# Decoder layer on eight cores: first halves of two tiles' products issued together, weight casts in six pieces, new instruction orders

## The chip, the cores and the metric

The kernel runs on 8 cores of one Trainium2 chip. Each core takes 4 of the 32 sequences (four tiles, t = 0 to 3, of 128 tokens by 256 features) and a copy of all weights; the cores do not talk to each other. The time is that of the slowest core, in microseconds (us). Engines: PE is TensorE, ACT is ScalarE, DVE is VectorE, POOL is GpSimd; SP is the queue that issues nearly all the transfers.

## The reference, cut to what matters

```python
x = layernorm(x + self_attention(x, w_qkv, w_proj))         # 16 heads of 16; q, k rms-normalised;
                                                            # y -= (y . v/|v|) v/|v| before w_proj
x = layernorm(x + block_attention(x, ctx, Wq, bq, Wk, bk, Wv, bv))   # softmax inside blocks of 8 tokens
wg, wu, wd = (w.astype(float32) / 127 for w in (w_gate, w_up, w_down))   # int32 weights
h = silu(x @ wg.T) * (x @ wu.T)
out = layernorm(x + h @ wd.T)
```

## The kernel before, in words

Every engine runs one list of calls, written out by hand in its block, and waits on semaphores inside each call. Nothing is scheduled at run time: an engine that waits holds up all that stands behind it in its own list. There are 16 DMA engines, served by the ring of SP (queue q1 in the profile) and the ring of ACT (q10). ACT issues the first weight halves, SP all the rest.

The 256 features are two halves, c = 0 and c = 1, that add up in PSUM. `qkv_half(t, c)` multiplies half c of tile t, first by the query and key columns (512 wide, it needs `wqk<c>`), then by the value columns (256 wide, it needs `wv<c>`). A tile's results are released only by its second half: `qk_done` lets ACT take squares, `v_done` lets it copy values. Then, for each tile: DVE sums the squares, ACT makes log and exponential (`log_mean`, `exp_root`), DVE finishes the root (`newton`) and scales q and k (`normalise`), PE turns them (`turn_qk`), ACT copies them out (`copy_even`, `copy_odd`, `copy_keys`), PE makes the scores, ACT the exponentials (`exps`), PE the weighted values. `keys` and `values` project the context; after them SP spreads k and v by small transfers. Then come the part taken off along v (`along_unit`, `dots`, POOL's `along`, `take_off`, POOL's `share`), the projection (`proj`), the first residual and layernorm (`residual1` to `norm1`, with POOL's `deviation` for the root), the block attention (`cross_query`, `cross_scores`, `block_max`, `below_max`, `block_exp`, `turn_p`, `copy_p`, `cross_values`, `block_sums`, `block_mean`), a second layernorm, and the feed-forward part (`gate_up`, `down`) with a third.

The integer weights are loaded over their own places and cast to float by POOL: one `weights_float` call for each matrix, 1536 columns each. `gate_up(0, 0)` waits for two of these casts, `down(0, 0)` for three. The orders around them, as they stand before:

```python
load_x(0); load_qkv_weights(1); load_x(1); load_x(2); ...            # SP
qkv_first(0); qkv_second(0); v(1); v(2); v(3); qk(1); turn_qk(0); keys(0); keys(1); ...   # PE
weights_float(pool, 0); value_unit(pool, 0); along(pool, 0); share(pool, 0); ...          # POOL
```

Of the kernel before, what the change touches and what calls it, by code (L numbers as in the profile page):

```python
# [14 lines left out]
C = D // P  # L15
# [37 lines left out]
def decoder_layer(nc, x_feat, x_rows, ctx_feat, w_qkv, w_proj, w_q, w_kv, b_q, b_kv, w_gate, w_up, w_down, out):  # L53
# [29 lines left out]
    with ctx:  # L83
# [130 lines left out]

        def weights_float(eng, n):
            name, raw, w = (("gate", igate, wgate), ("up", iup, wup), ("down", idown, wdown))[n]
            eng.wait_ge(sem(f"raw_{name}"), 16)
            eng.tensor_copy(w[:, :, :], raw[:, :, :]).then_inc(sem("w_float"), 1)  # L218

        @block.sync  # L220
        def _(sp):
            def load_x(t):
                sp.dma_start(x_in[:, t, :, :].rearrange("p c t -> p (c t)"), x_feat[t, :, :]).then_inc(sem(f"x_in{t}"), 16)
# [44 lines left out]

            load_x(0)
            load_qkv_weights(1)  # L270
            load_x(1)
            load_x(2)
# [19 lines left out]
        def _(act):  # L292
# [133 lines left out]
            square(0)  # L426
            square_values(0)
            log_mean(0)
            copy_values(0)
            exp_root(0)  # L430
            square_values(1)
            square_values(2)
            copy_keys(0)
            square(1)
            copy_values(1)
            copy_odd(0)
            copy_values(2)
            copy_even(0)
            copy_values(3)
            square_values(3)  # L440
            log_mean(1)
            exp_root(1)
            square(2)
            key_feat(0)
            log_mean(2)
            exps(0, 0)
            copy_odd(1)
            exps(0, 1)
            exp_root(2)
            copy_even(1)  # L450
            copy_keys(1)
            copy_strips(0)
            exps(1, 0)
            copy_odd(2)
            exps(1, 1)
            copy_even(2)
            square(3)
            copy_keys(2)
            log_mean(3)
# [15 lines left out]
            x1_feat(1)  # L475
            y_feat(2)
            query_feat(1)
            block_exp(0)
            y_feat(3)
            copy_p(0)  # L480
            block_exp(1)
# [5 lines left out]
            block_exp(2)  # L487
            x2_high(0)
            block_exp(3)
            copy_p(2)  # L490
            x2_high(1)
            copy_p(3)
            silus()
            gate(0, 0)
            hidden_high(0, 0)
            gate(0, 1)
            x2_high(2)
            x2_high(3)
            hidden_high(0, 1)
            gate(0, 2)  # L500
            hidden_high(0, 2)
# [8 lines left out]
        def _(pool):  # L510
# [37 lines left out]
            for n in range(2):  # L548
                clear_values(n)
            weights_float(pool, 0)  # L550
            value_unit(pool, 0)
            along(pool, 0)
            share(pool, 0)
            value_unit(pool, 1)
            along(pool, 1)
            deviation(1, 0)
            share(pool, 1)
            value_unit(pool, 2)
            weights_float(pool, 1)
            along(pool, 2)  # L560
# [4 lines left out]
            share(pool, 3)  # L565
            deviation(1, 2)
            deviation(1, 3)
            add_attended(pool, 0)
# [9 lines left out]
            hidden_low(pool, 0, 2)  # L578
            weights_float(pool, 2)
            hidden_low(pool, 1, 0)  # L580
# [8 lines left out]
        def _(dve):  # L589
# [100 lines left out]
            def norm1(t):  # L690
                scale_by(1, t, x1_tok, "x1_done")
# [46 lines left out]
            def norm2(t):  # L738
                scale_by(2, t, x2_tok, "x2_done")
# [31 lines left out]
            parities()  # L771
            sum_squares(0)
            sum_values(0)
            newton(0)
            normalise(0)
            sum_values(1)
            sum_squares(1)
            sum_values(2)
            sum_values(3)
            newton(1)  # L780
            normalise(1)
            key_feat(1)
            sum_squares(2)
            value_rows(0)
            newton(2)
# [3 lines left out]
            along_unit(0)  # L789
            dots(0)  # L790
            take_off(0)
            denominators(0)
            sum_squares(3)
            newton(3)
            normalise(3)
            along_unit(1)
            dots(1)
            residual1(0)
            statistics1(0)
            denominators(1)  # L800
            spread1(0)
# [3 lines left out]
            dots(2)  # L805
            denominators(2)
            residual1(1)
            statistics1(1)
            spread1(1)
            take_off(2)  # L810
            norm1(1)
            block_max(0)
            along_unit(3)
            dots(3)
            below_max(0)
            denominators(3)
# [3 lines left out]
            spread1(2)  # L820
            block_max(1)
            norm1(2)
            below_max(1)
            residual1(3)
# [3 lines left out]
            block_mean(0)  # L828
            norm1(3)
            statistics2(0)  # L830
            spread2(0)
            block_sums(1)
            block_mean(1)
            block_max(2)
            norm2(0)
            statistics2(1)
            below_max(2)
            spread2(1)
# [41 lines left out]
        def _(pe):  # L880
# [177 lines left out]
            def gate_up(p, d):  # L1058
# [4 lines left out]
                if k == 0:  # L1063
                    pe.wait_ge(sem("w_float"), 2)
                if k < 2:
# [29 lines left out]
            qkv_first(0)  # L1095
            qkv_second(0)
            v(1)
            v(2)
            v(3)
            qk(1)  # L1100
            turn_qk(0)
            keys(0)
            keys(1)
            qk(2)
            turn_qk(1)
            scores(0)
            values(0)
# [3 lines left out]
            scores(1)  # L1111
            turn_y(0)
            turn_qk(2)
            qk(3)
            weighted_values(1, 0)
# [16 lines left out]
            cross_scores(0)  # L1132
            turn_x1(1)
            turn_y(3)
            turn_left(2)
            cross_query(1)
            proj(2)
            cross_scores(1)
            turn_left(3)
            turn_p(0)  # L1140
            proj(3)
            turn_x1(2)
            cross_values(0)
            turn_p(1)
# [68 lines left out]
```

## Time and profile before

| what | value |
|---|---|
| device time, median of 3 runs | 82.77 us (82.58 to 82.86) |
| the profiled execution's own time | 82.93 us |
| its span (slowest core, core 0) | 81.2 us, the cores 79.7 to 81.2 |
| busy: PE, DVE, ACT, POOL | 71.3, 51.7, 41.5, 36.3 us |
| moved by DMA | 7.63 MB in 7129 packets |
| chain that ended last | PE 61%, DVE 11%, DMA 8%, ACT 7% of the span |

The time is the span and 1.7 us around it. The share of PE is high, but what matters is where PE waits: up to 7.4 us for the first weights, and in short stretches later. The four lists of calls are coupled, so a row in the wrong place on ACT, DVE or POOL is only felt if PE, or the chain to PE, is waiting for it.

### The profile page before, as it was taken

The numbers are of one execution on the slowest core, as the hardware profiler recorded it, in microseconds if no ns is written. First come the engines' busy times: TensorE is split into PE (matmuls) and PEld (weight loads), VectorE is DVE, ScalarE is ACT, GpSimd is POOL, SyncE is SP. The second block draws the span as 40 slices with busy tenths as digits, with TensorE's granted clock in tenths as the row PEclk, the third lists the DMA queues.
The fourth block names the chain that finished last, engine by engine and source line by source line (L and its number), as shares of the span: only waits on it lengthen the run. The fifth ranks groups of instructions, "written<-read, shape, count | busy, mean of one in ns | idle before, by whom it ended". The sixth has DMA issues, their size and how long they took to land.

```text
span 81.2 us, 2098 instructions; the slowest of 8 cores (79.7 to 81.2 us)
## 1 busy us (share of the span) xinstructions
PE 71.3 (88%) x809; PEld 54.3 (67%) x809; DVE 51.7 (64%) x133; ACT 41.5 (51%) x87; POOL 36.3 (45%) x59
## 2 busy tenths in 40 slices
PE   4983999999999999899999999867999999999600
PEld 1323685446777756779786787635999999999500
DVE  3870263467179456956789989975387633378970
ACT  1400460954972988949745465347806853840000
POOL 5999000000073161388636235420083659888530
PEclk9999999999999999999999999996599999999995
DMA  0999987899998522321100000000000000000104
GB/s 0 242 145 273 261 242 61 274 299 329 349 325 236 158 60 57 57 44 29 24 8 0 0 8 4 0 0 0 8 0 0 0 8 0 0 0 0 65 34 160
DMA packets 7129, 7.63 MB, mean 94 GB/s; under 512 B 3408, under 2 KB 5840, under 8 KB 7120
## 3 DMA queue, kind: packets, MB, share of 16 engines
q1 hardware_dynamic: 6832, 7.12, 32.7%
q10 hardware_dynamic: 288, 0.39, 2.3%
q8 instruction: 6, 0.10, 0.5%
q14 instruction: 3, 0.02, 0.3%
HBM read 5.90 MB, written 0.52 MB: 79 GB/s over the span
## 4 chain that ended last, share of the span: by engine, by line
PE 61%; DVE 11%; DMA 8%; ACT 7%; issue 5%; POOL 3%; POOLq 1%; ACTq 1%
PE ps L1075 14%; DMA wqkv<-in_w_qkv 8%; PE ps L989 4%; PE ps L982 4%; PE ps L906 4%; PE ps L935 4%; PE ps L1009 4%; ACT e L355 4%; PE ps L1087 4%; PE ps L912 3%; PE ps L1046 3%; PE ps L953 3%; DVE x_tok L675 2%; POOL rstd L513 2%; PE ps L1036 2%
## 5 line engine op out<-in xcount | busy, mean ns | idle before, releaser
L513 POOL TENSOR_TENSOR rstd<-ve,minus_half 128x1 f32<-128x1 f32 x12 | 6.9, 576 | 9.1 <-DVE ve L671 9.1
L206 POOL TENSOR_TENSOR hid_lo<-hid,hid_hi 128x512 fp32r<-128x512 f32 x6 | 7.7, 1298 | 3.2 <-ACT hid_hi L421 3.2
L355 ACT ACTIVATE e<-ps 128x1024 f32<-128x1024 f32 x8 | 8.0, 1026 | 0.5 <-PE ps L935 0.5
L218 POOL CAST wgate<-igate 128x1536 fp32r<-128x1536 int32 x1 | 1.5, 1466 | 14.4 <-DMA igate<-in_w_gate 14.4
L751 DVE SCALAR_TENSOR_TENSOR hid<-ps,silu 128x512 f32<-128x512 f32 x6 | 4.2, 692 | 5.5 <-ACT silu L416 4.2
L606 DVE TENSOR_REDUCE sums<-squares 128x32 f32<-128x512 f32 x4 | 2.7, 686 | 7.2 <-ACT squares L307 7.2
L675 DVE TENSOR_SCALAR x_tok<-x_tok,mv,rstd 128x256 f32<-128x256 f32 x12 | 5.8, 489 | 1.2 <-POOL rstd L513 1.0
L307 ACT ACTIVATE squares<-ps 128x512 f32<-128x512 f32 x4 | 2.4, 596 | 8.0 <-PE ps L884 6.0
L1075 PE MATMUL ps<-x_hi,wgate 128*128 128x256 f32 x24 | 6.2, 293 | 0.0
L1075 PE MATMUL ps<-x_lo,wgate 128*128 128x256 f32 x24 | 5.9, 279 | 0.0
L1075 PE MATMUL ps<-x_hi,wup 128*128 128x256 f32 x24 | 5.9, 280 | 0.0
L1075 PE MATMUL ps<-x_lo,wup 128*128 128x256 f32 x24 | 5.9, 279 | 0.0
L1087 PE MATMUL ps<-wdown,hid_hi 128*128 128x256 f32 x24 | 5.8, 283 | 0.0
L1087 PE MATMUL ps<-wdown,hid_lo 128*128 128x256 f32 x24 | 5.7, 280 | 0.0
L906 PE MATMUL ps<-wqkv,x_in 128*128 128x512 f32 x12 | 5.6, 592 | 0.0
L416 ACT ACTIVATE silu<-ps 128x512 f32<-128x512 f32 x6 | 3.6, 595 | 3.8 <-PE ps L1075 3.8
L186 POOL TENSOR_TENSOR y_along<-v_one,y_dot 128x256 f32<-128x256 f32 x4 | 2.5, 621 | 6.6 <-DVE y_dot L655 6.6
L665 DVE BATCH_NORM_STATS2 st<-x_tok 128x6 f32<-128x256 f32 x12 | 5.1, 426 | 0.3
L200 POOL TENSOR_TENSOR x_tok<-o_tok,x_tok 128x256 f32<-128x256 f32 x4 | 2.9, 732 | 5.2 <-DVE o_tok L726 5.1
L421 ACT ACTIVATE hid_hi<-hid 128x512 fp32r<-128x512 f32 x6 | 3.8, 631 | 2.8 <-DVE hid L751 2.8
L1075 PEld LDWEIGHTS ps<-x_hi,wgate 128*128 128x128 f32 x24 | 4.6, 191 | 0.2 <-issue 0.2
L1093 PE MATMUL ps<-warm 128*128 128x512 f16 x9 | 3.6, 582 | 1.1 <-DVE warm L593 1.1
(112 smaller groups left out, 193.2 us busy)
## 6 DMA issues: line engine op xcount, KB each, us to landing
igate<-in_w_gate SPq DMA_DIRECT2D x1, 768.0 KB, 9.8
iup<-in_w_up SPq DMA_DIRECT2D x1, 768.0 KB, 11.5
idown<-in_w_down SPq DMA_DIRECT2D x1, 768.0 KB, 13.8
v_spread<-v_rows SPq DMA_DIRECT2D x16, 34.0 KB, 2.0
x_in<-in_x_feat SPq DMA_DIRECT2D x4, 128.0 KB, 6.3
wxkv<-in_w_kv SPq DMA_DIRECT2D x1, 512.0 KB, 8.0
ctx_in<-in_ctx_feat SPq DMA_DIRECT2D x4, 128.0 KB, 6.9
x_tok<-in_x_rows SPq DMA_DIRECT2D x4, 128.0 KB, 7.5
```

Of the source, the lines that this page charges most:

```text
L206: eng.tensor_tensor(hid_lo[:, k, :, :, :].rearrange("p j t k -> p (j t k)"), hid[:, k % 2, :], f32(hid_hi[:, k, :, :, :].rearrange("p j t ...
L355: act.activation(e[:, t % 2, c, :, :], ps[:, 0:ROWS, c * D:(c + 1) * D], ACT.Exp, scale=SCORE_SCALE / 4)\
L416: act.activation(silu[:, k % 2, :], ps[:, GATE_BANK[k % 2], :], ACT.Silu, scale=DEQUANT).then_inc(sem("silu"), 1)
L421: act.activation(hid_hi[:, k, :, :, :].rearrange("p j t k -> p (j t k)"), hid[:, k % 2, :], ACT.Copy)\
L513: pool.tensor_tensor(rstd[n - 1][:, t:t + 1], ve[n - 1][:, t:t + 1], minus_half[:, :], ALU.pow).then_inc(sem(f"rstd{n}"), 1)
L665: dve.bn_stats(st[n - 1][:, t, :], src).then_inc(sem(f"st{n}"), 1)
L675: dve.tensor_scalar(x[:, t, :], x[:, t, :], mv[n - 1][:, t, 0:1], rstd[n - 1][:, t:t + 1], ALU.subtract, ALU.mult)\
L751: dve.scalar_tensor_tensor(hid[:, k % 2, :], ps[:, UP_BANK[k % 2], :], DEQUANT * DEQUANT, silu[:, k % 2, :], ALU.mult, ALU.mult).then_inc( ...
L906: i = pe.matmul(ps[:, QK_BANK[t], :], x_in[:, t, c, :], wqkv[:, c, 0:2 * D], start=c == 0, stop=c == C - 1)
L1075: i = pe.matmul(ps[:, bank, j * D:(j + 1) * D], w[:, c, units], x[:, p, c, :, :].rearrange("p t k -> p (t k)"), start=first, stop=last)
L1087: i = pe.matmul(ps[:, DOWN_BANK[t], 0:D], h[:, k, j, t % 2, :], wdown[:, 2 * d + j, :], start=first, stop=last)
L1093: pe.matmul(ps[:, WARM_BANK, 0:WARM_COLS], warm[:, :], warm[:, :].unsqueeze(1).to_broadcast([P, WARM_COLS // P, P]), start=True, stop=True)
```

## The change

It does five things. SP loads x of tile 1 ahead of the second weight half. PE runs the first halves of tiles 0 and 1, then the second halves of both; with them the separate `v(1)` and `qk(1)` are gone. Each cast of 1536 columns becomes two of 768, and POOL makes them at other places. The waits that count casts ask for 4 and 6 in place of 2 and 3. The lists of ACT, DVE and PE are put in another order in several places. The calls and their sizes are the same otherwise.

```diff
-        def weights_float(eng, n):
-            name, raw, w = (("gate", igate, wgate), ("up", iup, wup), ("down", idown, wdown))[n]
+        def weights_float(eng, n, half):
+            name, raw, w, parts = (("gate", igate, wgate, C), ("up", iup, wup, C), ("down", idown, wdown, 2 * UNITS))[n]
+            some = slice(half * parts // 2, (half + 1) * parts // 2)
             eng.wait_ge(sem(f"raw_{name}"), 16)
-            eng.tensor_copy(w[:, :, :], raw[:, :, :]).then_inc(sem("w_float"), 1)
+            eng.tensor_copy(w[:, some, :], raw[:, some, :]).then_inc(sem("w_float"), 1)
...
             load_x(0)
+            load_x(1)
             load_qkv_weights(1)
-            load_x(1)
...
-                    pe.wait_ge(sem("w_float"), 2)
+                    pe.wait_ge(sem("w_float"), 4)
...
-                    pe.wait_ge(sem("w_float"), 3)
+                    pe.wait_ge(sem("w_float"), 6)
```

The start of PE's list, before. L884 and L888 are the query/key and the value product of a half, L912 is `v`, L906 is `qk`, L920 is `turn_qk`, L982 is `keys`.

```order
3 L884 MATMUL ps<-wqkv,x_in 128x512 [waits wqk0,x_in0]
4 L888 MATMUL ps<-wqkv,x_in 128x256 [waits wv0]
5 L884 MATMUL ps<-wqkv,x_in 128x512 [waits wqk1]
6 L888 MATMUL ps<-wqkv,x_in 128x256 [waits wv1]
7 L912 MATMUL ps<-wqkv,x_in 128x256 [waits x_in1]
9 L912 MATMUL ps<-wqkv,x_in 128x256 [waits x_in2]
11 L912 MATMUL ps<-wqkv,x_in 128x256 [waits x_in3]
13 L906 MATMUL ps<-wqkv,x_in 128x512 [waits x_in1]
15 L920 MATMUL ps<-identf,qk_n 128x128 [waits qk_n,ident]
17 L982 MATMUL ps<-ctx_in,wxkv 128x512 [waits ctx_in,wxkv]
```

The same place now; L888, L892, L916, L924, L986 and L939 are the two products of a half, `v`, `turn_qk`, `keys` and `scores`.

```order
3 L888 MATMUL ps<-wqkv,x_in 128x512 [waits wqk0,x_in0]
4 L892 MATMUL ps<-wqkv,x_in 128x256 [waits wv0]
5 L888 MATMUL ps<-wqkv,x_in 128x512 [waits wqk0,x_in1]
6 L892 MATMUL ps<-wqkv,x_in 128x256 [waits wv0]
7 L888 MATMUL ps<-wqkv,x_in 128x512 [waits wqk1]
8 L892 MATMUL ps<-wqkv,x_in 128x256 [waits wv1]
9 L888 MATMUL ps<-wqkv,x_in 128x512 [waits wqk1]
10 L892 MATMUL ps<-wqkv,x_in 128x256 [waits wv1]
11 L916 MATMUL ps<-wqkv,x_in 128x256 [waits x_in2]
15 L986 MATMUL ps<-ctx_in,wxkv 128x512 [waits ctx_in,wxkv]
17 L924 MATMUL ps<-identf,qk_n 128x128 [waits qk_n,ident]
20 L939 MATMUL ps<-q_m,k_t 128x256 [waits q_even,k_out,q_odd,v_squares,v_out]
```

Tile 1's first half stands ahead of tile 0's second, half of `keys` ahead of the first turn, and `scores(0)` ahead of `turn_qk(1)` and `qk(2)`.

POOL's list from the casts on, before (L212 `value_unit`, L186 `along`, L194 `share`, L513 `deviation`, L218 the casts):

```order
24 L218 CAST wgate<-igate 128x1536
25 L212 TENSOR_TENSOR v_unit<-v_one,v_inv 128x256
26 L186 TENSOR_TENSOR y_along<-v_one,y_dot 128x256
27 L194 TENSOR_TENSOR y_tok<-y_left,y_den 128x256
28 L212 TENSOR_TENSOR v_unit<-v_one,v_inv 128x256
29 L186 TENSOR_TENSOR y_along<-v_one,y_dot 128x256
```

And now (L219 the casts):

```order
24 L212 TENSOR_TENSOR v_unit<-v_one,v_inv 128x256
25 L186 TENSOR_TENSOR y_along<-v_one,y_dot 128x256
26 L219 CAST wgate<-igate 128x768
27 L194 TENSOR_TENSOR y_tok<-y_left,y_den 128x256
28 L212 TENSOR_TENSOR v_unit<-v_one,v_inv 128x256
29 L219 CAST wgate<-igate 128x768
30 L219 CAST wup<-iup 128x768 x2
31 L186 TENSOR_TENSOR y_along<-v_one,y_dot 128x256
```

One half cast now stands between `along(0)` and `share(0)`, three between `value_unit(1)` and `along(1)`. The two of wdown stand behind `deviation(1, 2)`.

DVE's list at the first layernorm of tiles 2 and 3, before (L707 `block_max`, L714 `below_max`, L642 `along_unit`, L675 a norm, L681 `residual1`):

```order
56 L707 TENSOR_REDUCE s_max<-ps 128x16
57 L642 TENSOR_TENSOR y_prod<-ps,v_unit 128x256
58 L655 TENSOR_REDUCE y_dot<-y_prod 128x16
59 L714 TENSOR_TENSOR s_sub<-ps,s_max 128x512
...
66 L707 TENSOR_REDUCE s_max<-ps 128x16
67 L675 TENSOR_SCALAR x_tok<-x_tok,mv_101,rstd_107 128x256
68 L714 TENSOR_TENSOR s_sub<-ps,s_max 128x512
69 L681 TENSOR_TENSOR x_tok<-ps,x_tok 128x256
```

And now (L711, L718, L646, L679, L685):

```order
56 L711 TENSOR_REDUCE s_max<-ps 128x16
57 L718 TENSOR_TENSOR s_sub<-ps,s_max 128x512
58 L646 TENSOR_TENSOR y_prod<-ps,v_unit 128x256
59 L659 TENSOR_REDUCE y_dot<-y_prod 128x16
...
66 L711 TENSOR_REDUCE s_max<-ps 128x16
67 L718 TENSOR_TENSOR s_sub<-ps,s_max 128x512
68 L679 TENSOR_SCALAR x_tok<-x_tok,mv_101,rstd_107 128x256
69 L685 TENSOR_TENSOR x_tok<-ps,x_tok 128x256
```

`below_max` moved ahead of `along_unit(3)` for tile 0 and ahead of `norm1(2)` for tile 1. On PE, in the same stretch, `turn_left(2)` now stands ahead of `turn_y(3)`, `turn_p(0)` ahead of `cross_scores(1)`, and `cross_values(0)` ahead of `proj(3)`.

## Rows read from the trace of the kernel before

**Rows 1.** Spans and mean granted TensorE clock by core.

```profile
core 0: 81.2 us, clock 0.967
core 1: 80.1 us, clock 0.988
```

**Rows 2.** Chain that ended last, core 0 (start us, us, what), its first 25 us.

```profile
1.22 6.11 DMA wqkv<-in_w_qkv
...
7.37 0.70 PE ps L888 x2
8.07 0.86 PE ps L884 x2
8.93 0.43 PE ps L888 x2
...
14.11 3.44 PE ps L982 x8
...
20.77 3.65 PE ps L989 x16
24.42 1.01 PE ps L953 x32
```

**Rows 3.** DMA issues (KB each, us to landing), the last row for 6.5 to 7.0 us.

```profile
wqkv<-in_w_qkv SPq DMA_DIRECT2D x1, 256.0 KB, 5.8
wqkv<-in_w_qkv ACTq DMA_DIRECT2D x1, 128.0 KB, 6.1
...
ctx_in<-in_ctx_feat SPq DMA_DIRECT2D x1, 128.0 KB, 6.5
```

**Rows 4.** DMA queues from 3.0 to 3.5 us: packets, MB, share.

```profile
q10 hardware_dynamic: 64, 0.13, 69.3%
q1 hardware_dynamic: 59, 0.06, 32.0%
```

**Rows 5.** Windows of core 0: busy PE, PEld, DVE, ACT, POOL, clock, DMA, GB/s.

```profile
4.00:5.50 1.50, 1.50 (x5) 0.45 (x3) 1.46 (x3) 0.00 (x0) 1.50 (x3) 1.00 0.95 133
5.50:8.00 2.50, 0.82 (x4) 0.58 (x4) 0.05 (x1) 0.00 (x0) 2.50 (x2) 1.00 1.01 251
...
56.00:58.00 2.00, 2.00 (x52) 1.67 (x54) 0.56 (x2) 1.53 (x4) 0.00 (x0) 0.50 0.03 8
```

**Rows 6.** The last of these windows on core 1.

```profile
56.00:58.00 2.00, 1.92 (x70) 1.49 (x69) 1.34 (x4) 1.98 (x4) 0.20 (x1) 1.00 0.04 8
```

**Rows 7.** Timeline of ACT from 14 us: start, us, line, operation.

```profile
14.42 0.59 ACT L307 ACTIVATE squares<-ps 128x512 f32<-128x512 f32 x1
14.90 0.39 ACT L311 ACTIVATE v_one<-ps 128x256 f32<-128x256 f32 x1
15.16 0.49 ACT L348 ACTIVATE q_m<-ps,parity 128x256 f32<-128x256 f32 x1
15.52 0.41 ACT L311 ACTIVATE v_one<-ps 128x256 f32<-128x256 f32 x1
```

**Rows 8.** Timeline of POOL and DVE, where both work on SBUF.

```profile
22.58 1.47 POOL L218 CAST wgate<-igate 128x1536 fp32r<-128x1536 int32 x1 [14.39 <-DMA igate<-in_w_gate]
23.41 0.68 DVE L612 TENSOR_TENSOR root_sq<-root 128x32 f32<-128x32 f32 x1
...
35.27 0.62 POOL L194 TENSOR_TENSOR y_tok<-y_left,y_den 128x256 f32<-128x256 f32 x1
35.34 0.70 DVE L675 TENSOR_SCALAR x_tok<-x_tok,mv,rstd 128x256 f32<-128x256 f32 x1 [0.34 <-POOL rstd L513]
35.85 0.67 POOL L212 TENSOR_TENSOR v_unit<-v_one,v_inv 128x256 f32<-128x256 f32 x1
```

**Rows 9.** Chain that ended last, core 0, from 31 to 54 us.

```profile
31.88 1.94 ACT e L355 x2
...
49.67 0.37 PE ps L1000 x2
...
53.48 0.70 DVE s_max L707
```

More of the change, by code:

```diff
@@ L427, in _ @@
             square_values(0)
+            copy_values(0)
+            copy_values(1)
             log_mean(0)
-            copy_values(0)
             exp_root(0)
+            square(1)
+            copy_values(2)
+            copy_values(3)
             square_values(1)
[L432 to L440, printed above, removed]
             log_mean(1)
             exp_root(1)
+            square_values(2)
+            copy_even(0)
+            copy_odd(0)
+            square_values(3)
+            copy_keys(0)
+            key_feat(0)
+            copy_keys(1)
+            exps(0, 0)
             square(2)
-            key_feat(0)
+            exps(0, 1)
+            copy_even(1)
             log_mean(2)
-            exps(0, 0)
             copy_odd(1)
-            exps(0, 1)
             exp_root(2)
-            copy_even(1)
-            copy_keys(1)
             copy_strips(0)
             exps(1, 0)
+            exps(1, 1)
+            square(3)
+            copy_even(2)
+            copy_keys(2)
             copy_odd(2)
[L455 to L458, printed above, removed]
             log_mean(3)
@@ L476, in _ @@
             y_feat(2)
+            block_exp(0)
             query_feat(1)
-            block_exp(0)
+            copy_p(0)
             y_feat(3)
-            copy_p(0)
             block_exp(1)
@@ L488, in _ @@
             x2_high(0)
+            copy_p(2)
             block_exp(3)
-            copy_p(2)
             x2_high(1)
@@ L498, in _ @@
             x2_high(3)
+            hidden_high(0, 0)
+            gate(0, 2)
             hidden_high(0, 1)
-            gate(0, 2)
             hidden_high(0, 2)
@@ L549, in _ @@
                 clear_values(n)
-            weights_float(pool, 0)
             value_unit(pool, 0)
             along(pool, 0)
+            weights_float(pool, 0, 0)
             share(pool, 0)
             value_unit(pool, 1)
+            weights_float(pool, 0, 1)
+            weights_float(pool, 1, 0)
+            weights_float(pool, 1, 1)
             along(pool, 1)
@@ L566, in _ @@
             deviation(1, 2)
+            weights_float(pool, 2, 0)
+            weights_float(pool, 2, 1)
             deviation(1, 3)
@@ L772, in _ @@
             sum_squares(0)
+            newton(0)
             sum_values(0)
-            newton(0)
             normalise(0)
+            sum_squares(1)
             sum_values(1)
-            sum_squares(1)
+            newton(1)
+            normalise(1)
             sum_values(2)
             sum_values(3)
-            newton(1)
-            normalise(1)
             key_feat(1)
+            value_rows(0)
             sum_squares(2)
-            value_rows(0)
             newton(2)
@@ L810, in _ @@
             take_off(2)
+            denominators(2)
             norm1(1)
             block_max(0)
+            below_max(0)
             along_unit(3)
             dots(3)
-            below_max(0)
             denominators(3)
@@ L821, in _ @@
             block_max(1)
+            below_max(1)
             norm1(2)
-            below_max(1)
             residual1(3)
@@ L835, in _ @@
             norm2(0)
+            below_max(2)
             statistics2(1)
-            below_max(2)
             spread2(1)
@@ L1095, in _ @@
             qkv_first(0)
+            qkv_first(1)
             qkv_second(0)
-            v(1)
+            qkv_second(1)
             v(2)
             v(3)
-            qk(1)
+            keys(0)
             turn_qk(0)
-            keys(0)
             keys(1)
+            scores(0)
+            turn_qk(1)
             qk(2)
-            turn_qk(1)
-            scores(0)
             values(0)
@@ L1133, in _ @@
             turn_x1(1)
+            turn_left(2)
             turn_y(3)
-            turn_left(2)
             cross_query(1)
             proj(2)
+            turn_p(0)
             cross_scores(1)
             turn_left(3)
-            turn_p(0)
+            cross_values(0)
             proj(3)
             turn_x1(2)
-            cross_values(0)
             turn_p(1)
```

12 lines of the change are left out of this document (4 added, 8 removed).

## The prediction

> **What bounds the kernel now.** I read the spans by core first. Core 0 takes 81.2 us and core 1 takes 80.1 [rows 1]; the windows tell why: from 56 to 58 us core 0 is granted half the clock (0.50, the 1.2 GHz level), core 1 the full one (1.00, 2.4 GHz) [rows 5, 6]. The same work at that place ends about 1 us apart. Nothing else sets core 0 apart, so I work on its chain and keep this microsecond as a lottery.
>
> Second, the chain that ended last. It begins with a transfer: the value columns of the first weight half, issued by ACT at 1.22 and waited for until 7.33. From 7.37 the chain is PE without a hole up to 24.42 and through the weighted values of tile 0 [rows 2]. So whatever happens on ACT, DVE or POOL in those 17 us costs nothing as long as PE never waits, and the only lever on this stage is the moment at which the value columns of half 0 land. After that the chain alternates between ACT's exponentials, DVE and PE up to 54 us [rows 9], and the feed-forward part is PE alone.
>
> Third, the DMA side of the first 8 us. All 16 engines are busy (0.95 and 1.01 of them) yet move 133 GB/s from 4.0 to 5.5 us and 251 GB/s from 5.5 to 8.0 [rows 5]. The two queues take turns: from 3.0 to 3.5 us q10 (ACT) moved 64 packets and q1 (SP) 59, while the bytes were 0.13 and 0.06 MB [rows 4]. Packets are shared evenly, bytes are not.
>
> **The change, part by part.**
>
> *First halves together.* This looks like more work for PE before the second half lands, but the list of PE still asks for the value product of tile 0 right behind its first product, and that waits for the value columns of half 0. Tile 1's first half stands behind it. PE therefore starts again at the same landing as before. The second half had landed by then: 1.24 + 5.8 = 7.04 us [rows 3], since it is issued at 1.24, right behind x of tile 0. Before, PE wanted it at 8.07 [rows 2] and did not wait. So the pairing removes no wait by itself: 0.
>
> *x of tile 1 ahead of the second half, on SP.* This does act on the landing. Up to the end of the value columns each engine moves 24 KB of q10 (256 + 128 KB over 16). Beside them, packet by packet, q1 moved x of tile 0 (8 KB an engine) and then packets of the second half, 2 KB each as the byte to packet ratio shows on q10's weights [rows 4]. Now 8 of these places hold packets of x of tile 1, 1 KB each. At equal turns q10's 16 packets meet 8 + 8 KB in place of 8 + 16 KB: 8 KB less per engine, 128 KB in all. At 133 to 251 GB/s that would be 0.5 to 1.0 us. But q1 is ahead of q10 when q10 starts, and about half of the gain is given back, since q1's next packets are then 2 KB where they were 1 KB (value columns of half 1). I count 64 to 96 KB at some 250 GB/s: 0.25 to 0.4 us, and take 0.35 us earlier. Bounds: 0.6 us earlier (all 128 KB at 213 GB/s, between the two windows); 0.3 us later, if the engines that finish last are ruled by something else than bytes, for which the low 133 GB/s at full occupancy speaks. The Trainium skill says the same of the turns (DMA: Bandwidth & Descriptors, Queues, rings and completion order: each engine goes round its rings by packet); its packet, however, would be a run of about 9 to 17 descriptors. By that rule the order within q1 would matter in coarser steps, and the landing might not move at all; the even counts of this trace [rows 4] fit single-row turns better.
>
> The second half and its value columns now land later, by about the 128 KB put ahead: 7.04 + 0.5 = 7.5 us and later. PE wants them after four first products: 7.37 + 0.70 + 0.86 + 0.43 = 9.36, less 0.35: about 9.0. No wait.
>
> *Does PE stay fed up to 24.42?* The sum of its products is the same, so only new waits count. A query/key product of a half takes 0.86 us, a value product 0.43, the first one 0.70 [rows 2]. Counted from the same start, 7.37, the last second half ends at 7.37 + 0.70 + 3 x 0.86 + 3 x 0.43 = 11.94.
> - `keys(0)` is due after four more value products, at 13.66, less 0.35: 13.3. Its last context tile is issued at about 6.6 and takes 6.5 us [rows 3]: 13.1. It fits by 0.2; in the old order it was due only at 14.11 [rows 2].
> - `scores(0)` is due after `keys(0)`, a turn and `keys(1)`: 13.66 + 1.72 + 0.44 + 1.72 = 17.54 (`keys` took 3.44 for both [rows 2]). ACT starts a 512 wide copy or square every 0.48 us, a 256 wide one every 0.27, a masked copy of q every 0.36 [rows 7]. Its list waits at `copy_values(1)` for the second value product of tile 1 (11.94), then runs through twelve operations; `copy_keys(0)` ends at 17.36. Margin 0.2, tight but there.
> - The exponentials of tile 0 are done by 22.3, wanted at 24.4. On DVE `value_rows(0)` now stands ahead of `sum_squares(2)` and holds it to 23.4, but `turn_qk(2)` is only wanted at 28.8.
>
> So this stage moves with its start: -0.35.
>
> *24 to 40 us.* ACT's exponentials of tile 2 start at 31.88 [rows 9]. `square(3)` and `turn_qk(2)` were reordered so that ACT no longer idles 0.5 us for the sums, but the scores of tile 2 end only at 31.7 and PE is busy up to there, and `share(0)`, with a half cast ahead of it, is ready at 30.5, 0.2 us later than it was wanted. Both cancel: 0, between -0.1 and +0.3. A half cast costs 1.47 / 2 = 0.74 us [rows 8]. One lies in the gap in which POOL waited for `take_off(0)`. Three run from about 31.1 to 33.4, and `along(1)` starts at 33.5: hidden, with 0.1 to spare. The cast of wup that stood at 36.5 goes, and nobody waited for it.
>
> *40 to 57 us.* `below_max(0)` comes 1 us earlier and `turn_p(0)` ahead of `cross_scores(1)` pushes these scores and `block_max(1)` back by 0.4 and 0.25. Since `norm1(2)` now stands behind `below_max(1)`, it starts at 46.6, not 45.8, so `turn_x1(2)` starts at 47.0 instead of 46.4, with PE idle for 0.3. `cross_values(0)` is already done by then, so `cross_values(1)` ends at 49.4, 0.25 earlier than the 49.67 at which `turn_x1(3)` began [rows 9]. But `norm1(3)` follows `proj(3)`, which moved behind `cross_values(0)`: it ends at 49.7, so `turn_x1(3)` starts at 49.74: +0.07. From there the chain is the old one (`cross_query(3)`, `cross_scores(3)`, `block_max(3)` at 53.48 [rows 9], `norm2(1)`, `turn_p(3)`, `copy_p(3)`). `copy_p(2)` ahead of `block_exp(3)` falls in an idle stretch of ACT and `copy_p(3)` is bound by `turn_p(3)`: 0. The stage costs +0.07.
>
> *Feed-forward.* PE is never idle there; without POOL's cast between `hidden_low(0, 2)` and `hidden_low(1, 0)` the latter starts 0.05 us earlier at most: 0.
>
> Sum: -0.35 + 0.00 + 0.07 = -0.28. On the profiled execution, 82.93 (span 81.2 and 1.7 around it), that is 82.65; it stood 0.16 above the median of 82.77, so the median to expect is 82.5.
>
> **The rivals.**
>
> *A (the start gains nothing).* The landing is ruled by the slow 4.0 to 5.5 us stretch rather than by the bytes ahead. Then 0.00 + 0.07: 82.8. For it: 133 GB/s at 0.95 occupancy [rows 5]. Against it: afterwards the rate follows bytes.
>
> *B (DVE shut out by two casts).* DVE and POOL share a way to SBUF. `root_sq` started at 23.41 during the cast and took 0.68 us, ending with it; `norm1(0)` took 0.70 beside `share(1)`, and ended 0.15 after it although POOL's next operation followed at once [rows 8]. So a blocked operation seems to get its turn between two of POOL's. Now `norm1(2)`, due at 46.6, meets the casts of wdown (45.98 to 46.72 and to 47.46). If it gets its turn at 46.72, nothing is lost. If not, it ends at 47.6, `turn_x1(2)` and `residual1(3)` slip, and `turn_x1(3)` starts at 50.4: +0.7 on the path, in sum +0.35 to +0.4: 83.15. It decides as soon as the second cast starts ahead of DVE's turn. The Trainium skill (SBUF, the section on the two sides, engine ports and DMA ports) calls it an exclusive lock held for a whole instruction, the one that starts first keeping the other out. By that rule alone a chain of casts need not let DVE in; rows 8 show that it was let in once.
>
> *C (the clock step goes).* If the slowest core no longer falls to 0.50 at 56 us, its 1.0 us returns and the next core decides: 0.5 us more gain, 82.0. It fell behind the stretch after 53.48 [rows 9] in which PE waits for `block_max(3)`, `below_max(3)` and `norm2(1)`, and that stretch stays, so I hold it unlikely.
>
> *D (more of the start).* All 128 KB count: 82.2.
>
> **How the numbers follow.** Forecast 50%, A 17%, B and other new waits of that size 17%, C 8%, D 8%. Runs of this kernel can't be told apart below about 0.3%, 0.25 us. The forecast lies near that bound, so I give it 28 of its 50 to faster, 20 to the same, 2 to slower; A 2, 12, 3; B 1, 1, 15; C and D to faster but for 1. Faster 0.46, same 0.34, slower 0.20. The range runs from C, 81.9, to a bit above B, 83.3.
>
> **What would show it.** The first value product starts at about 7.0 instead of 7.37, and the gap from it to the weighted values of tile 0 stays 17.05 us. No wait of PE for `keys` or `scores(0)` over 0.1 us. The casts take 0.74 us each. `norm1(2)` at 46.3 in the new count takes under 0.5 us. `turn_x1(3)` to `gate_up` is as long as before at the same clock. The prediction is wrong if the value columns land later, if PE waits anywhere before 24 us, or if POOL's `along(1)` starts late.

## The result and the profile after

The changed kernel is slower: 1.020 times the kernel before (95% interval 1.016 to 1.024), some 84.4 us against 82.8. A forecast of 82.5 us with 83.3 as its upper end missed it, and on the wrong side. Many executions of both kernels lie near 91 us because the cores of one die, or of both, show a much lower clock, so the ratios are of undisturbed executions alone (three of the changed kernel), and cores are compared that held the full clock. The profiled execution of the changed kernel took 85.61 us: its slowest core, core 7, had its context last and went through one stretch at half clock. Core 1 did not, neither before nor after, so I follow core 1, and name the other cores where they differ.

The spans by core of the changed kernel:

```profile
core 1: 82.5 us, clock 0.996
...
core 7: 83.9 us, clock 0.967
```

The window from 58 to 60 us, first on core 1, then on core 7 (columns as in [rows 5]):

```profile
58.00:60.00 2.00, 1.92 (x69) 1.49 (x69) 1.18 (x4) 1.80 (x3) 0.04 (x1) 1.00 0.03 8
...
58.00:60.00 2.00, 2.00 (x26) 1.62 (x30) 0.69 (x2) 1.09 (x3) 0.00 (x0) 0.50 0.04 8
```

Core 1 went from 80.1 us [rows 1] to 82.5. The step to the 0.50 clock that cost core 0 its microsecond before [rows 5] has moved to core 7. It explains nothing of core 1's 2.4 us, but it does hide a part of the loss in the ratio. I call full-clock cores those with a mean clock of 0.978 or more. They take 82.1 us on the average in the three executions that count of the changed kernel, and 80.1 to 80.2 in 59 of the kernel before: 2.0 us more, where the times differ by 1.6. In the kernel before the slowest core lies 1.0 us above that average, and in 51 of the 59 it is one with the step. In the three of the changed kernel it lies 0.6 above, and one of them had no core with the step.

The page of the changed kernel (core 7), busy time and what ended last:

```profile
PE 73.0 (87%) x809; PEld 54.4 (65%) x809; DVE 53.6 (64%) x133; ACT 42.1 (50%) x87; POOL 36.5 (43%) x62
...
PE 50%; DVE 20%; DMA 9%; issue 8%; SPq 6%; ACT 2%; POOL 1%; POOLq 1%; DVEq 0%; ACTq 0%
```

That is the first sign: as many instructions on DVE, yet 53.6 us busy where it was 51.7, and DVE's share of the chain is 20% where it was 11%. Operations of DVE became longer, and they stand on the path. The chain that ended last on core 1 names them (start us, us, what):

```profile
13.48 1.96 PE ps L986 x4
...
24.47 1.01 PE ps L957 x32
...
31.01 0.76 DVE root_sq L616
...
31.80 0.74 DVE root_u L618
...
32.56 0.75 DVE root_n L621
...
35.39 1.08 PE ps L957 x32
...
48.02 1.09 DVE x_tok L679
...
49.15 0.44 PE ps L1004 x2
...
57.49 0.44 PE ps L1059 x2
```

The first weighted values (24.47) are where they were (24.44 on this core before; the table below takes the start of the first matmul from the timeline, 0.07 us ahead of the chain's piece). Then come the three operations of `newton(3)`, 0.75 us each, and `norm1(2)` with 1.09. The timeline of POOL and DVE on the same core shows what lies beside them:

```profile
28.97 0.82 POOL L219 CAST wgate<-igate 128x768 fp32r<-128x768 int32 x1
29.06 0.42 DVE L665 TENSOR_TENSOR y_left<-ps,y_along 128x256 f32<-128x256 f32 x1 [0.57 <-POOL y_along L186]
29.53 0.69 DVE L610 TENSOR_REDUCE sums<-squares 128x32 f32<-128x512 f32 x1
...
30.89 0.82 POOL L219 CAST wgate<-igate 128x768 fp32r<-128x768 int32 x1
31.01 0.75 DVE L616 TENSOR_TENSOR root_sq<-root 128x32 f32<-128x32 f32 x1 [0.79 <-ACT root L328]
31.66 1.60 POOL L219 CAST wup<-iup 128x768 fp32r<-128x768 int32 x2
31.80 0.73 DVE L618 SCALAR_TENSOR_TENSOR root_u<-sums,rms_eps,root_sq 128x32 f32<-128x32 f32 x1
32.56 0.74 DVE L621 SCALAR_TENSOR_TENSOR root_n<-root_u,root 128x32 f32<-128x32 f32 x1
...
47.36 1.59 POOL L219 CAST wdown<-idown 128x768 fp32r<-128x768 int32 x2
47.41 0.69 DVE L718 TENSOR_TENSOR s_sub<-ps,s_max 128x512 f32<-128x512 f32 x1
48.02 1.08 DVE L679 TENSOR_SCALAR x_tok<-x_tok,mv,rstd 128x256 f32<-128x256 f32 x1
```

The reader should see a staircase: three casts back to back, and one short DVE operation under each, ending just behind it. The three work on 32 columns each and took this long on the same core before:

```profile
31.27 0.19 DVE L612 TENSOR_TENSOR root_sq<-root 128x32 f32<-128x32 f32 x1 [0.65 <-ACT root L327]
31.50 0.25 DVE L614 SCALAR_TENSOR_TENSOR root_u<-sums,rms_eps,root_sq 128x32 f32<-128x32 f32 x1
31.79 0.19 DVE L617 SCALAR_TENSOR_TENSOR root_n<-root_u,root 128x32 f32<-128x32 f32 x1
```

The excess is 0.56 + 0.48 + 0.55 = 1.59 us. `y_left`, which reads PSUM and one tile of SBUF, and `sums`, which reads one tile of SBUF, ran beside a cast at their usual 0.42 and 0.69. So not every DVE operation is held; of those seen, `root_sq` and its kin and `norm1` are.

Three distances on PE, on core 1, tell each stage apart: the start of the weighted values of tiles 0, 1 and 2 (W0, W1, W2), and of `turn_x2(1)` (T), behind which the stages are of fixed length (from T to the end of the `down` products of tile 1: 17.1 us, after as before).

| kernel | W0 | W1 to W2 | W2 to T | T | ratio to before (95%) |
|---|---|---|---|---|---|
| before | 24.37 | 4.76 | 21.37 | 55.33 | 1 |
| changed | 24.40 | 6.16 | 22.10 | 57.49 | 1.020 (1.016 to 1.024) |
| e1_old_casts | 24.33 | 4.66 | 21.69 | 55.51 | 1.002 (0.997 to 1.007) |
| e2_casts_only | 24.24 | 5.83 | 21.78 | 56.68 | 1.017 (1.007 to 1.027) |
| e3_start_only | 23.68 | 4.77 | 21.33 | 54.61 | 0.997 (0.993 to 1.002) |
| e4_old_casts_norm | 23.95 | 4.85 | 21.65 | 55.28 | 0.998 (0.993 to 1.002) |
| e5_quarter_casts | 23.92 | 5.21 | 22.11 | 56.07 | 1.002 (0.998 to 1.006) |
| e6_wdown_back | 23.95 | 6.17 | 21.59 | 56.54 | 1.011 (1.003 to 1.020) |
| e8_x1_load_only | 23.68 | 4.77 | 21.32 | 54.60 | 0.997 (0.993 to 1.001) |
| e11_one_cast | 24.14 | 4.95 | 21.68 | 55.60 | two timings: 83.2 us, before 82.9 |

For the changed kernel against before, that is 0.03 at the start, +1.40 in the second stage, +0.73 in the third, 2.16 in sum. The means of all eight cores are -0.17, +1.40 and +0.69, in sum 1.92, which fits the 2.0 us above. The start differs from core to core with the landings; the two distances hardly do, apart from the cores named below.

### The profile page after: what moved, and what is told of

Same layout as the page of the kernel before. It is cut to its first block, busy times and chain, and to the rows that moved or that the text cites. A ratio compares the mean times of both kernels' runs of the same rounds, so it can differ in the third digit from the quotient of the medians.

```text
span 83.9 us, 2102 instructions; the slowest of 8 cores (81.2 to 83.9 us)
## 1 busy us (share of the span) xinstructions
PE 73.0 (87%) x809; PEld 54.4 (65%) x809; DVE 53.6 (64%) x133; ACT 42.1 (50%) x87; POOL 36.5 (43%) x62
## 4 chain that ended last, share of the span: by engine, by line
PE 50%; DVE 20%; DMA 9%; issue 8%; SPq 6%; ACT 2%; POOL 1%; POOLq 1%; DVEq 0%; ACTq 0%
PE ps L1079 14%; DMA ctx_in<-in_ctx_feat 9%; PE ps L986 4%; DVE x_tok L679 4%; PE ps L910 4%; PE ps L993 4%; PE ps L939 4%; PE ps L1091 3%; PE ps L1050 3%; DVE s_max L711 3%; PE ps L957 2%; DVE st L669 2%; SPq L227 2%; SPq L224 2%; PE ps L1059 2%
## 5 line engine op out<-in xcount | busy, mean ns | idle before, releaser
L212 POOL TENSOR_TENSOR v_unit<-v_one,v_inv 128x256 f32<-128x256 f32 x4 | 2.6, 644 | 18.8 <-DVE v_inv L639 18.8
L679 DVE TENSOR_SCALAR x_tok<-x_tok,mv,rstd 128x256 f32<-128x256 f32 x12 | 6.7, 567 | 0.9 <-POOL rstd L514 0.8
L186 POOL TENSOR_TENSOR y_along<-v_one,y_dot 128x256 f32<-128x256 f32 x4 | 2.5, 619 | 6.3 <-DVE y_dot L659 6.3
L888 PE MATMUL ps<-wqkv,x_in 128*128 128x512 f32 x8 | 5.0, 710 | 0.0
L957 PE MATMUL ps<-e,v_one 128*32 128x128 f32 x128 | 4.3, 275 | 0.7 <-DVE x_tok L685 0.7
L986 PE MATMUL ps<-ctx_in,wxkv 128*128 128x512 f32 x8 | 3.8, 602 | 1.0 <-DMA ctx_in<-in_ctx_feat 1.0
```

The lines of the kernel that those rows point to most:

```text
L679: dve.tensor_scalar(x[:, t, :], x[:, t, :], mv[n - 1][:, t, 0:1], rstd[n - 1][:, t:t + 1], ALU.subtract, ALU.mult)\
L888: i = pe.matmul(ps[:, QK_BANK[t], :], x_in[:, t, c, :], wqkv[:, c, 0:2 * D], start=first, stop=last)
L957: i = pe.matmul(ps[32 * (h % HG):32 * (h % HG + 1), Y_BANK[t], h // HG * P:(h // HG + 1) * P], v_one[:, t, h, :], e[:, t % 2, c, r, par * ...
L986: i = pe.matmul(ps[:, KEY_BANK[b], :], wxkv[:, c, b * P:(b + 1) * P], ctx_in[:, :, c, :], start=c == 0, stop=c == C - 1)
```

## The experiments

My theory once I had these rows (theory 1): a cast on POOL keeps a DVE operation with two SBUF inputs out until the cast ends; three casts in a row price each link of a dependent chain with one cast. The rival (theory 2): the new orders of ACT, DVE and PE cost the time and the casts only sit beside them.

**e1_old_casts** puts POOL's casts back:

```diff
+            weights_float(pool, 0, 0)
+            weights_float(pool, 0, 1)
             value_unit(pool, 0)
             along(pool, 0)
-            weights_float(pool, 0, 0)
             share(pool, 0)
             value_unit(pool, 1)
-            weights_float(pool, 0, 1)
-            weights_float(pool, 1, 0)
-            weights_float(pool, 1, 1)
             along(pool, 1)
...
             value_unit(pool, 2)
+            weights_float(pool, 1, 0)
+            weights_float(pool, 1, 1)
...
-            weights_float(pool, 2, 0)
-            weights_float(pool, 2, 1)
...
             hidden_low(pool, 0, 2)
+            weights_float(pool, 2, 0)
+            weights_float(pool, 2, 1)
```

> The changed kernel with POOL's list as in the kernel before: both half casts of wgate ahead of value_unit(0), both of wup behind value_unit(2), both of wdown behind hidden_low(0, 2). Theory 1 (a cast of POOL keeps one DVE operation out for its whole length, so three casts cost the three chained operations of newton(3) some 0.5 us each): root_sq, root_u and root_n of tile 3 take 0.2 to 0.25 us again, the weighted values of tile 2 start 1.3 to 1.5 us earlier, norm1(2) takes 0.4 instead of 1.08, and the time is 1.5 to 2.2 us under the changed kernel's: 82.5 to 83.1. Theory 2 (the new orders of ACT, DVE and PE are what costs, the casts only sit beside them): less than 0.5 us is gained, 84 or more.

Measured: 1.002 of before, so 1.7% under the changed kernel. The chain of roots on core 1, DVE's timeline:

```profile
30.93 0.19 DVE L616 TENSOR_TENSOR root_sq<-root 128x32 f32<-128x32 f32 x1 [0.79 <-ACT root L328]
31.16 0.25 DVE L618 SCALAR_TENSOR_TENSOR root_u<-sums,rms_eps,root_sq 128x32 f32<-128x32 f32 x1
31.45 0.19 DVE L621 SCALAR_TENSOR_TENSOR root_n<-root_u,root 128x32 f32<-128x32 f32 x1
...
46.55 0.40 DVE L679 TENSOR_SCALAR x_tok<-x_tok,mv,rstd 128x256 f32<-128x256 f32 x1
```

All four are at their old length, and the whole of the 1.4 us of the second stage is gone, here and on five other cores. Theory 2 falls. What the new orders of ACT, DVE and PE cost by themselves is what is left: W2 to T is 0.3 us longer than before.

Cores 0 and 2 of this run kept 0.8 and 0.7 us of the second stage (W1 to W2 5.48 and 5.37), by the same cause one tile earlier. The integer weights landed late there, so the two casts of wgate ran from 23.54 and 24.31, over the roots of tile 2: `root_sq` took 0.57 and 0.46, `root_u` 0.73 on both. The kernel before shows such lengths too (`root_sq` 1.18 on core 3, `root_u` 1.34 on core 4) and W1 to W2 is 4.77 or 4.76 on each of its cores: there the roots came about 1 us earlier and had slack. The new order of DVE, `value_rows(0)` ahead of `sum_squares(2)`, used that slack up.

**e2_casts_only** is the reverse: the kernel before with the changed kernel's POOL list and half casts, and the waits for 4 and 6 of them.

```diff
-            weights_float(pool, 0)
             value_unit(pool, 0)
             along(pool, 0)
+            weights_float(pool, 0, 0)
             share(pool, 0)
             value_unit(pool, 1)
+            weights_float(pool, 0, 1)
+            weights_float(pool, 1, 0)
+            weights_float(pool, 1, 1)
             along(pool, 1)
...
+            weights_float(pool, 2, 0)
+            weights_float(pool, 2, 1)
```

> The kernel before with the changed kernel's POOL list and its half casts, all else as before. Theory 1: slower than before by 1.3 to 2.2 us (newton(3) between the three casts, norm1(2) beside the casts of wdown), 84.1 to 85.0. Theory 2: within 0.4 us of before. In this order norm1(2) stands ahead of below_max(1), so it may slip past the casts of wdown, which makes the lower end the likelier.

Measured: 1.017 (1.007 to 1.027, from two timings). The casts alone make most of the loss: by the distances on core 1 1.07 + 0.41 = 1.48 us of 2.13. Here `root_sq` slipped in between two casts and only two links were held (POOL and DVE, core 1):

```profile
31.14 0.23 DVE L616 TENSOR_TENSOR root_sq<-root 128x32 f32<-128x32 f32 x1 [0.65 <-ACT root L328]
31.27 1.60 POOL L219 CAST wup<-iup 128x768 fp32r<-128x768 int32 x2
31.41 0.73 DVE L618 SCALAR_TENSOR_TENSOR root_u<-sums,rms_eps,root_sq 128x32 f32<-128x32 f32 x1
32.18 0.73 DVE L621 SCALAR_TENSOR_TENSOR root_n<-root_u,root 128x32 f32<-128x32 f32 x1
...
46.63 1.65 POOL L219 CAST wdown<-idown 128x768 fp32r<-128x768 int32 x2
46.71 0.89 DVE L679 TENSOR_SCALAR x_tok<-x_tok,mv,rstd 128x256 f32<-128x256 f32 x1
```

W1 to W2 is 5.83: 1.07 for two links in place of 1.40 for three. And `norm1(2)` got its turn between the two casts (it ended at 47.60, the first cast at about 47.45), where on core 1 of the changed kernel it waited for both (49.10, behind 48.95). The difference is when it came. In e2 it came 0.08 us behind the start of the first cast and took 0.89 on all eight cores. In the changed kernel it came behind `below_max(1)`, 0.66 us into a cast of 0.82, and seven cores lost the second cast's length as well. Core 2 came at the same 0.66 and slipped in:

```profile
46.85 1.75 POOL L219 CAST wdown<-idown 128x768 fp32r<-128x768 int32 x2
...
47.51 0.40 DVE L679 TENSOR_SCALAR x_tok<-x_tok,mv,rstd 128x256 f32<-128x256 f32 x1
```

There the casts took 1.75 in place of 1.59, so DVE held POOL up, and W2 to T was 21.59 in place of 22.10: the same kernel, in the same execution, without this one wait.

**e4_old_casts_norm** is e1 with `norm1(2)` ahead of `below_max(1)` again:

```diff
             block_max(1)
-            below_max(1)
             norm1(2)
+            below_max(1)
```

> The kernel of e1_old_casts with norm1(2) ahead of below_max(1) on DVE, as before the change. If that swap delays turn_x1(2) on the path, this is 0.2 to 0.6 us faster than e1_old_casts; if the wait for block_max(1) and the casts were all of it, the two agree within 0.2 us.

Measured: 0.998, and W2 to T 21.65 against 21.69. The intervals overlap, so the times do not tell the two apart, and W2 to T differs by 0.04. (W1 to W2 is 4.85 here because `root_sq` of tile 2 took 0.43 beside a cast on this core; six cores have 4.65 or 4.66.) Without casts beside it the swap of these two costs next to nothing. Which of the other moves makes the 0.3 us of W2 to T was not separated.

**e6_wdown_back** takes only the casts of wdown out of the third stage:

```diff
             deviation(1, 2)
-            weights_float(pool, 2, 0)
-            weights_float(pool, 2, 1)
             deviation(1, 3)
...
             hidden_low(pool, 0, 2)
+            weights_float(pool, 2, 0)
+            weights_float(pool, 2, 1)
```

> The changed kernel with only the two casts of wdown put back behind hidden_low(0, 2). Theory 1: norm1(2) takes 0.4 us instead of 1.08, turn_x1(2) follows the weighted values of tile 2 by 13.2 us as in e1_old_casts instead of 13.8, the loss of 1.4 us at newton(3) stays; 0.3 to 0.8 us faster than the changed kernel. If norm1(2) was only late because of its new place behind below_max(1): no gain.

Measured: 1.011, 0.8% under the changed kernel. W1 to W2 stays at 6.17, W2 to T drops from 22.10 to 21.59: the casts of wdown cost 0.5 us through `norm1(2)`, the same as core 2 of the changed kernel shows.

**e5_quarter_casts** asks what is held, and for how long. The three half casts become six quarters at the same place:

```diff
+        def weights_quarter(eng, n, half, q):
+            name, raw, w = (("gate", igate, wgate), ("up", iup, wup))[n]
+            some = slice(q * HID // 2, (q + 1) * HID // 2)
+            eng.wait_ge(sem(f"raw_{name}"), 16)
+            eng.tensor_copy(w[:, half, some], raw[:, half, some]).then_inc(sem("w_float"), 1)
...
-            weights_float(pool, 0, 1)
-            weights_float(pool, 1, 0)
-            weights_float(pool, 1, 1)
+            for n, half in ((0, 1), (1, 0), (1, 1)):
+                for q in range(2):
+                    weights_quarter(pool, n, half, q)
```

> The changed kernel with its three half casts behind value_unit(1) cut into six quarter casts of 384 columns at the same place (the casts that are waited for are counted as 7 and 9). Theory 1a (a DVE operation with two SBUF inputs is held until the POOL instruction that is running ends, and then gets its turn): root_sq, root_u and root_n of tile 3 take about 0.35 to 0.45 us each instead of 0.75, so the weighted values of tile 2 start about 1.0 us earlier than in the changed kernel (34.4 or so on a core with the same start), and the time falls by 0.8 to 1.1 us. Theory 1b (the two engines share the bandwidth, and what counts is how many bytes POOL casts meanwhile): the three operations take as long in sum, 2.2 us, and nothing is gained.

The timeline of POOL and DVE, core 1:

```profile
30.42 0.95 POOL L219 CAST wgate<-igate 128x384 fp32r<-128x384 int32 x2
30.52 0.44 DVE L622 TENSOR_TENSOR root_sq<-root 128x32 f32<-128x32 f32 x1 [0.79 <-ACT root L334]
31.00 0.41 DVE L624 SCALAR_TENSOR_TENSOR root_u<-sums,rms_eps,root_sq 128x32 f32<-128x32 f32 x1
31.32 1.86 POOL L219 CAST wup<-iup 128x384 fp32r<-128x384 int32 x4
31.44 0.42 DVE L627 SCALAR_TENSOR_TENSOR root_n<-root_u,root 128x32 f32<-128x32 f32 x1
```

The links fell from 0.75 to 0.42 us, as theory 1a asks, while POOL still cast throughout. The time of a link follows the length of the cast that is running, not the bytes cast; 1b falls. W1 to W2 is 5.21, 0.95 less than with halves. The ratio fell from 1.020 to 1.002, more than these 0.95 us. The full-clock cores went from 82.1 to 80.9, 1.2 us; 0.3 of that is the start (W0 at 23.83 on the mean of the cores, not 24.12), which the cut of the casts does not explain. The rest of the ratio's fall is the kernel before, whose time was 83.1 us beside this run and 82.8 beside the changed kernel.

**e11_one_cast** is e1 with one half cast put back behind `value_unit(1)`:

```diff
             weights_float(pool, 0, 0)
-            weights_float(pool, 0, 1)
             value_unit(pool, 0)
             along(pool, 0)
             share(pool, 0)
             value_unit(pool, 1)
+            weights_float(pool, 0, 1)
             along(pool, 1)
```

> The kernel of e1_old_casts with one half cast (the second of wgate) put back behind value_unit(1). Theory 1a (one running POOL instruction holds one DVE operation, until it ends): root_sq of tile 3 takes about 0.75 us, root_u and root_n 0.25 and 0.19 again, newton(3) and normalise(3) come 0.5 us later than in e1_old_casts, and since turn_qk(3) had some slack there, the weighted values of tile 2 follow those of tile 1 by 4.8 to 5.1 us (4.66 in e1_old_casts, 6.16 in the changed kernel); time 0 to 0.4 us over e1_old_casts. If the price did not grow with the number of casts (one cast already shuts the whole chain out), the distance would be near 6 us.

```profile
30.44 0.83 POOL L219 CAST wgate<-igate 128x768 fp32r<-128x768 int32 x1
30.75 0.57 DVE L616 TENSOR_TENSOR root_sq<-root 128x32 f32<-128x32 f32 x1 [0.79 <-ACT root L328]
31.35 0.25 DVE L618 SCALAR_TENSOR_TENSOR root_u<-sums,rms_eps,root_sq 128x32 f32<-128x32 f32 x1
```

One cast holds one link (0.57) and leaves the next alone. W1 to W2: 4.66 with no cast, 4.95 with one, 6.16 with three. Two timings are too few for an interval, so the trace alone speaks here. It closes the account: what the three operations took too long, less 0.09 us of slack, is what W1 to W2 grew by over e1, for one cast (0.38, grew 0.29), for quarters (0.64, grew 0.55) and for three halves (1.59, grew 1.50).

**The start.** e3_start_only takes the other half of the change alone:

```diff
             load_x(0)
+            load_x(1)
             load_qkv_weights(1)
-            load_x(1)
...
             qkv_first(0)
+            qkv_first(1)
             qkv_second(0)
-            v(1)
+            qkv_second(1)
             v(2)
             v(3)
-            qk(1)
             turn_qk(0)
```

> The kernel before with x of tile 1 loaded ahead and the first halves of tiles 0 and 1 ahead of their second ones; all else as before. Theory A (the earlier landing is real, some 0.4 to 1.0 us, but keys(0) waits for the context tiles at 13.0 to 13.9 us, so it is given back): the first value product starts at 6.0 to 6.9 us, PE idles ahead of keys(0), and the time is within 0.3 us of before. Theory B (the start's gain reaches the end): 0.4 us or more faster than before.

e8_x1_load_only keeps only the load:

```diff
             load_x(0)
+            load_x(1)
             load_qkv_weights(1)
-            load_x(1)
```

> The kernel before with x of tile 1 loaded ahead of the second weight half, and nothing else. By the turns of the two queues the first value product starts at 6.0 to 6.9 us instead of 6.8 to 7.4. PE then wants the second half at once, at 6.8 to 7.6, where it may land later: if PE waits there, the pairing of the first halves in e3_start_only is what makes the earlier landing useful, and this kernel is 0.2 to 0.5 us slower than e3_start_only; if not, they agree.

On core 1 the first value product started at 6.22 in e3 and 6.14 in e8, where it was 7.39. W0 came at 23.68 in both, 0.69 earlier than before. Core 1 was lucky in both: on the mean of the eight cores the first value product came 0.88 and 0.71 us earlier, and W0 at 23.98 and 24.27, where it was 24.29. What became of half a microsecond is in PE's timeline, e8 first:

```profile
6.14 0.59 PE L888 MATMUL ps<-wqkv,x_in 128*128 128x256 f32 x2
7.13 1.13 PE L884 MATMUL ps<-wqkv,x_in 128*128 128x512 f32 x2 [0.40 <-DMA wqkv<-in_w_qkv]
```

and e3:

```profile
10.52 1.89 PE L912 MATMUL ps<-wqkv,x_in 128*128 128x256 f32 x8
12.81 0.63 PE L920 MATMUL ps<-identf,qk_n 128*128 128x128 f32 x4 [0.40 <-DVE qk_n L624]
```

Without the pairing PE waits 0.4 us for the second half; with it, it does not, but tile 0's results come later and PE waits 0.4 us for the scaled q and k at `turn_qk(0)`. The pairing moves the wait to another place. I ran e3 again, as e10_start_again:

> The kernel of e3_start_only once more, beside e9_keys_first on the same chip: 0.2 to 0.5 us under before, its first result (ratio 0.997) confirmed with a tighter interval, or within 0.1% of before if that was chance.

Measured: 1.000 (0.996 to 1.004); the first time it had been 0.997 (0.993 to 1.002), and e8 0.997 (0.993 to 1.001). In the repeat W0 was 24.25 on the mean of the cores, with the first value product at 6.69. The earlier landing is there in each trace; what reaches W0 moves with the landings, from nothing to 0.3 us, and is under what these timings resolve.

**e7_start_ctx_act** let ACT issue the context loads:

```diff
             load_qkv_weights(0)
+            for t in range(NT):
+                load_ctx(t)
             logs_and_exps()
```

> The kernel of e3_start_only with the four context loads issued by ACT right behind the first weight half instead of by SP behind wxkv. Theory A (keys(0) waits for the last context tile at 13.0 to 13.9 us, because SP issues it only at 5.7 to 6.3 us): the context lands by 11 to 12 us, keys(0) starts at once behind v(3), and 0.3 to 1.0 us is gained over e3_start_only. Rival: the second half or x of tiles 2 and 3 land later by the bytes put among them, PE waits there instead, and the time is that of e3_start_only or worse.

Measured: 0.997 (0.994 to 1.001), no better than e3. PE waited for `turn_qk(0)` (0.29 us on core 1), so an earlier context had nothing to feed. **e9_keys_first** then set `keys(0)` ahead of that turn:

```diff
-            turn_qk(0)
             keys(0)
+            turn_qk(0)
             keys(1)
...
             square_values(2)
-            copy_keys(0)
             square(1)
             copy_values(1)
-            copy_odd(0)
             copy_values(2)
+            copy_keys(0)
+            copy_odd(0)
             copy_even(0)
             copy_values(3)
```

> The kernel of e7_start_ctx_act with keys(0) ahead of turn_qk(0) on PE, and on ACT square(1), copy_values(1) and copy_values(2) ahead of copy_keys(0). In e7_start_ctx_act PE stood idle for 0.4 to 0.6 us ahead of turn_qk(0), whose q and k were not scaled yet, while the context was there. Theory A: keys(0) starts at 12.3 to 12.8 us (its weights land at about 12.3), the weighted values of tile 0 start 0.3 to 0.6 us earlier than in e7_start_ctx_act, and the time is 0.5 to 1.0 us under before. Rival: ACT's copies of tile 0's k and q come late for qk(2), and the gain is lost there: time as e7_start_ctx_act.

Measured: 1.009 (1.006 to 1.013), slower, where the rival expected the time of e7. PE's timeline on core 1 shows two waits:

```profile
13.62 1.98 PE L985 MATMUL ps<-ctx_in,wxkv 128*128 128x512 f32 x4 [0.51 <-DMA wxkv<-in_w_kv]
...
19.72 0.66 PE L923 MATMUL ps<-identf,qk_n 128*128 128x128 f32 x4 [0.25 <-DVE qk_n L627]
```

The first, for the weights of `keys`, which now landed behind the context, is there on cores 1 and 7 only. The second, at `turn_qk(1)`, is there on all eight; that ACT's crowded copies cause it was not separated. Neither explains the time: W1 to W2 and W2 to T are as before, and the full-clock cores of this trace take 80.0 to 80.2 us, where those of its other executions average 80.6. What costs the 0.9% stays open. No version beat the kernel before by more than its uncertainty.

## Why the prediction was wrong, point by point

*The start, -0.35.* The landing moved in the direction that the packet count gave, and further: the first value product started at 6.60 on the mean of the eight cores where it had been 7.29 (core 1: 6.93 and 7.39), 0.69 us, past the bound of 0.6. What failed is "13.1. It fits by 0.2": the last context tile was issued at 5.9 and took 7.5 us on core 1, so `keys(0)` waited until 13.48 and W0 stayed at 24.40. The chain of the changed kernel begins with this transfer:

```profile
5.89 7.46 DMA ctx_in<-in_ctx_feat
```

I had read the tile's landing from one core with a slack of 0.2 us, less than the spread of the cores (`keys(0)` starts between 12.4 and 13.95). Cores 2 and 3 did not wait, and there W0 follows the first value product by 16.99 and 17.00, close to the forecast's 17.05. Over the eight cores W0 came 0.17 us earlier: half of the 0.35 was kept.

*"Three run from about 31.1 to 33.4, and `along(1)` starts at 33.5: hidden".* This is the step that failed, and 1.40 us of the result. I asked who waits behind the casts on POOL, and missed who is kept out on DVE. On POOL the reading was right: on core 1 the casts ended at 33.26, and POOL then stood idle for 1.63 us until `along(1)` could start at 34.88, because DVE was late with `y_dot`. (The casts took 0.82 us each, 0.77 from start to start, not 0.74.) The row with `root_sq` at 0.68 us beside a cast [rows 8] was in my hands, and I used it for `norm1(2)` alone. Beside the three casts stood the very operation of that row with its two followers. The sum put their wait at nothing, and measured it is 1.59 us. The chain behind it was not traced to the end either: W2 waits for `residual1(0)` too, which stands on DVE behind `newton(3)`, `normalise(3)` and the dots of tile 1:

```profile
35.39 1.08 PE L957 MATMUL ps<-e,v_one 128*32 128x128 f32 x32 [0.66 <-DVE x_tok L685]
```

*Rival B, 17%.* `norm1(2)` behind the casts of wdown did decide, at +0.5 (e6), near its +0.7. The belief that DVE gets its turn between two of POOL's instructions holds for the roots and for `norm1(2)` in e2, on all eight cores each, and failed here on seven of eight. In all those that had it, DVE's operation had stood waiting since the first half of the cast; `norm1(2)`, behind `below_max(1)`, came less than 0.2 us before the cast's end. What decides so close a race, won once at the same 0.66, no run separates. The price was on the path wherever it was paid. The Trainium skill has the general rule (SBUF — State Buffer, SBUF: two separate sides: the pair of ports goes whole to the one that starts first, and a DVE operation with two SBUF inputs asks for it against a GpSimd operation that reads SBUF). This case's traces agree in both directions: `root_sq`, `root_u`, `root_n` at 0.75 beside a cast, `sums` with one SBUF input at its usual 0.69. `norm1` reads one SBUF tile and two values per row and is held as well (1.08 against 0.40), so the count of tiles is not all of the test.

*"+0.07" for 40 to 57 us.* Mis-sized: without any cast there, the new orders cost 0.3 us (e1, e4), mostly between W2 and `turn_x1(3)` (16.02 in e1, 15.70 before on core 1). Which move does it was not separated.

*The feed-forward part and the clock.* The products behind T take the same 17.1 us, as forecast. The step to 0.50 is still there on core 7, but one of three executions had no core with it. That is a part of rival C, which the forecast held unlikely; why the step comes on one core and not on another is not shown, and three executions are few.

## What to carry to other kernels

Before you slide work of POOL into a gap of POOL's, lay DVE's timeline beside it and mark each operation that reads two SBUF tiles or is a scalar operation from SBUF to SBUF: beside casts like these each link of a dependent chain pays the rest of a whole POOL instruction. If the work must lie there, make its pieces as short as DVE's links (0.42 instead of 0.75 us a link by cutting in two), or put it where DVE reads PSUM. A slack below the spread of the cores' landings is not slack. Read the same operation on all eight cores before you call its length given: the price of a cast stood in the trace of the kernel before, as `root_sq` between 0.18 and 1.18 us.

## What I had not expected of the hardware

One DVE operation of 32 columns, 0.19 us long, cost 1.38 us beside an uncut cast of 1536 columns (e3_start_only, core 1), harmless there, since PE came to that tile's turn more than 2 us later:

```profile
22.74 1.38 DVE L612 TENSOR_TENSOR root_sq<-root 128x32 f32<-128x32 f32 x1
```

The cast in halves (0.82 us for 768 columns, 1.59 for two) takes longer in sum than the whole (1.46), and the quarters 1.86 for four, so each cut costs POOL about 0.13 us while it frees DVE.
